# Sampling of a deformable convolution: two groups per product over dense values, and rows dealt to the partitions in steps of four

## The diff under test

The values are held dense, 256 channels a slot. A product takes two neighbouring groups of values (32 channels) and both groups' bands (2 x 56 columns) and so gives a 2 x 2 block of which only the two diagonal parts are wanted. There are 112 products a column in place of 448. ScalarE takes one half with a factor that is 1 or 0 by partition (`sides`), and VectorE adds the other half with the opposite factor (`join`, a new operation). The output of `column` and `yT` have the two channel halves innermost. Image rows are dealt to the 64 partitions of an image with a step of four: a band load of 16 rows goes to partitions a, a+4, a+8, ..., and the value rows are read from DRAM in the matching order. The mask has eight buffers in place of four.

```diff
 def pieces():
-    for b in range(2):
-        for p0 in range(0, APART, PIECE):
+    for a in range(STEP):          # STEP = APART // PIECE
+        for b in range(2):
+            p0 = a * PIECE
             y0, y1 = max(0, p0 - SPAN + 1), min(SIDE, p0 + PIECE)
-            yield b, p0, y0, y1
+            yield b, a, p0, y0, y1
+def comb(b, a):
+    return slice(b * APART + a, (b + 1) * APART, STEP)
...
-        v_sb = sb("v", [P, RING, GROUPS, 2 * GC])
+        v_sb = sb("v", [P, RING, C])
+        sides = sb("sides", [P, 2])
...
-        mask = sb("mask", [PIX, 4, KG])
+        mask = sb("mask", [PIX, COLS, KG])
...
-        yT = sb("yT", [P, 2, KC, PIX])
+        yT = sb("yT", [P, 2, PIX, KC])
...
+        def half_of(q, t):
+            return y_ps[:, q % 2, :, t * KC * SIDE:(t + 1) * KC * SIDE]
+        def turned(q):
+            return yT[:, q % 2].rearrange("p (b y) c -> p b (y c)", b=2)
...
-                    sp.dma_start(v_sb[b * APART:(b + 1) * APART, slot, :, 0:GC],
-                                 bass.AP(xp.tensor, first, [[C, APART], [GC, GROUPS], [1, GC]])).then_inc(v_ready[slot], 16)
+                    sp.dma_start(v_sb[b * APART:(b + 1) * APART, slot], bass.AP(xp.tensor, first, [[C, PIECE], [PIECE * C, STEP], [1, C]]))\
+                        .then_inc(v_ready[slot], 16)
...
-                    sp.dma_start(band[b * APART + p0:b * APART + p0 + PIECE, q % 2, y0:y1].rearrange("p y e -> p (y e)"),
+                    sp.dma_start(band[comb(b, a), q % 2, y0:y1].rearrange("p y e -> p (y e)"),
                                  bass.AP(sheets.tensor, first, [[LINE, PIECE], [1, (y1 - y0) * ROW]])).then_inc(band_ready[q % 2], 16)
...
-            pool.memset(v_sb[:], 0.0).then_inc(emptied, 1)
...
-                wait(v, approved, g - 3)
+                wait(v, approved, g - COLS + 1)
...
+            def join(g, q):            # VectorE, once a column, ahead of scale and the taps
+                v.wait_ge(y_halved, g + 1)
+                v.scalar_tensor_tensor(out=turned(q), in0=half_of(q, 1), scalar=sides[:, 1:2], in1=turned(q), op0=ALU.mult,
+                                       op1=ALU.add).then_inc(y_taken, 1)
...
-                act.activation(yT[:, q % 2].rearrange("p c (b y) -> p b c y", b=2),
-                               y_ps[:, q % 2, :, 0:KC * SIDE].rearrange("p b (c y) -> p b c y", c=KC), ACT.Copy).then_inc(y_taken, 1)
+                act.activation(turned(q), half_of(q, 0), ACT.Identity, scale=sides[:, 0:1]).then_inc(y_halved, 1)
...
-                for odd in range(2):
-                    for dx in range(SPAN):
-                        for b in range(2):
-                            for s in range(P // (2 * GC)):
-                                group = c * (GROUPS // KC) + 2 * s + odd
-                                at = (2 * group - odd) * GC
-                                rows = slice(b * APART, b * APART + WIDE)
-                                ins = pe.matmul(y_ps[2 * GC * s:2 * GC * (s + 1), q % 2, b, c * SIDE:(c + 1) * SIDE],
-                                                v_cols[rows, (q + dx) % RING, at:at + 2 * GC],
-                                                band[rows, q % 2, :, dx * GROUPS + group],
-                                                start=(c == 0 and odd == 0 and dx == 0), stop=(odd == 1 and dx == SPAN - 1),
-                                                skip_group_check=True)
+                for dx in range(SPAN):
+                    for b in range(2):
+                        rows = slice(b * APART, (b + 1) * APART)
+                        for s in range(P // (2 * GC)):
+                            group = c * (GROUPS // KC) + 2 * s
+                            at = dx * GROUPS + group
+                            to = y_ps[2 * GC * s:2 * GC * (s + 1), q % 2, b, 0:2 * KC * SIDE].rearrange("p (t y c) -> p c t y", t=2, c=KC)
+                            ins = pe.matmul(to[:, c],
+                                            v_sb[rows, (q + dx) % RING, group * GC:(group + 2) * GC],
+                                            band[rows, q % 2, :, at:at + 2].rearrange("p y g -> p g y"),
+                                            start=(c == 0 and dx == 0), stop=(dx == SPAN - 1), skip_group_check=True)
```

More of the change, by code:

```diff
@@ L254, in _ @@
             for s in range(SHEETS):
-                for b, p0, y0, y1 in pieces():
+                for b, a, p0, y0, y1 in pieces():
                     for e0 in range(y0 * ROW, y1 * ROW, 2 * MARGIN * C):
@@ L524 @@
 PIECE = 16
+STEP = APART // PIECE
 LINE = SIDE * ROW
@@ L546, in places, with dcn_sample @@
     return np.concatenate([own, np.broadcast_to(rest, (PIX, rest.size))], 1).astype(np.float32)
-def dcn_sample(nc, xp, om, reach, sheets, far_y, x, out, w_out, b_out, gain, bias, factor, ident, place, limit=float(REACH)):
+def dcn_sample(nc, xp, om, reach, sheets, far_y, x, out, w_out, b_out, gain, bias, factor, ident, place, halves, limit=float(REACH)):
     xv = x.rearrange("(h r g j) c -> h g r (j c)", h=2, r=PIX, g=CHUNKS)
@@ L643, in dcn_sample @@
         approved = sem("approved")
+        y_halved = sem("y_halved")
         y_taken = sem("y_taken")
@@ L655, in dcn_sample @@
         g_dma = sem("g_dma")
-        WLOADS = 8
+        WLOADS = 9
         BANDS = len(list(pieces()))
@@ L775, in _ @@
                              (gain_bc[:], row_bc(gain, PIX)), (bias_bc[:], row_bc(bias, PIX)), (fac_bc[:], row_bc(factor, PIX)),
-                             (reach_sb[:], reach), (place_sb[:], place)):
+                             (reach_sb[:], reach), (place_sb[:], place), (sides[:], halves)):
                 sp.dma_start(dst, src).then_inc(w_ready, 16)
@@ L779, in _ @@
                 load_om(g, g)
-            sp.wait_ge(emptied, 2)
+            sp.wait_ge(emptied, 1)
             spread_out(0, 0)
@@ L873, in general @@
                 for c in range(4):
-                    then(pool.tensor_tensor(g_w[:, c], g_w[:, c], mask[:, q % 4], ALU.mult))
+                    then(pool.tensor_tensor(g_w[:, c], g_w[:, c], mask[:, q], ALU.mult))
                 then(pool.tensor_scalar(g_low[:, 0], g_low[:, 0], float(h * WIDE + 1), float(2 * WIDE), ALU.add, ALU.mult))
@@ L911, in general @@
                         for p0 in range(0, P, PIECE):
-                            pool.dma_start(yT[p0:p0 + PIECE, q % 2, c], bass.AP(far_y.tensor, c * P + p0, [[1, PIECE], [C, PIX]]))\
+                            pool.dma_start(yT[p0:p0 + PIECE, q % 2, :, c], bass.AP(far_y.tensor, c * P + p0, [[1, PIECE], [C, PIX]]))\
                                 .then_inc(g_dma, 16)
@@ L948, in centre @@
                 v.wait_ge(maxed, g + 1)
-                wait(v, approved, g - 3)
-                v.tensor_tensor(mask[:, q % 4].rearrange("p (k g) -> p k g", g=GROUPS),
+                wait(v, approved, g - COLS + 1)
+                v.tensor_tensor(mask[:, q].rearrange("p (k g) -> p k g", g=GROUPS),
                                 om_sb[:, q % 4, 2 * KG:OM].rearrange("p (k g) -> p k g", g=GROUPS), spread(most_g[:], TAPS),
@@ L956, in sum_up @@
                 v.wait_ge(exped, g + 1)
-                v.tensor_reduce(total[:], mask[:, q % 4].rearrange("p (k g) -> p g k", g=GROUPS), AX.X, ALU.add).then_inc(summed, 1)
+                v.tensor_reduce(total[:], mask[:, q].rearrange("p (k g) -> p g k", g=GROUPS), AX.X, ALU.add).then_inc(summed, 1)
             def invert(g, q):
@@ L965, in divide @@
                 v.wait_ge(inverted, g + 1)
-                dst = mask[:, q % 4].rearrange("p (k g) -> p k g", g=GROUPS)
+                dst = mask[:, q].rearrange("p (k g) -> p k g", g=GROUPS)
                 v.tensor_tensor(dst, dst, spread(total[:], TAPS), ALU.mult).then_inc(masked, 1)
@@ L973, in weigh @@
                 wait(v, built, (g - 1) * TAPS)
-                v.tensor_tensor(hatm[:, q % 2], hat[:, q % 2, :, KG:2 * KG], spread(mask[:, q % 4], SH), ALU.mult)\
+                v.tensor_tensor(hatm[:, q % 2], hat[:, q % 2, :, KG:2 * KG], spread(mask[:, q], SH), ALU.mult)\
                     .then_inc(weighted, 1)
@@ L1035, in body @@
                     do(peak, 3)
+                    do(centre, 3)
+                    do(join, -1)
                     do(scale, -4)
-                    do(centre, 3)
                     do(add_x, -4)
@@ L1064, in _ @@
             walk(body)(v)
+            join(NCOL - 1, COLS - 1)
             for g in range(NCOL - 4, NCOL):
@@ L1091, in exp @@
                 act.wait_ge(centred, g + 1)
-                act.activation(mask[:, q % 4], mask[:, q % 4], ACT.Exp).then_inc(exped, 1)
+                act.activation(mask[:, q], mask[:, q], ACT.Exp).then_inc(exped, 1)
             def clear(g):
@@ L1143, in project @@
                 for c in range(KC):
-                    ins = pe.matmul(o_ps[0:PIX, q % 2, 0:C], yT[:, q % 2, c], wo_sb[:, c], start=(c == 0), stop=(c == KC - 1))
```

(19 more changed lines are left out.)

## The computation

```python
xp = x @ w_in + b_in
offset = x1 @ w_off + b_off
mask = softmax((x1 @ w_mask + b_mask).reshape(B, H, W, G, K))      # G = 16 groups, K = 9 taps
px = gx + dx + off[..., 0]; py = gy + dy + off[..., 1]
for cx, cy in ((x0, y0), (x0 + 1, y0), (x0, y0 + 1), (x0 + 1, y0 + 1)):
    wgt = (1 - abs(pxf - cx)) * (1 - abs(pyf - cy))
    acc = acc + (wgt * valid)[..., None] * take_along_axis(xg, idx)  # idx = cy * W + cx
y = (acc * mask).sum(taps)
out = y @ w_out + b_out                                              # then layer norm, gain, residual
```

## Baseline

| what | value |
|---|---|
| time before, median of 3 | 7958.25 us (7948.61 to 7962.72) |
| the profiled execution, time | 7953.78 us |
| its span | 7952.2 us |
| busy: PE, DVE, ACT, POOL | 5574.4, 4618.3, 3087.9, 2065.4 us |
| matmuls of the whole program | 91858, of which 50176 are those of `column` |
| 1800 to 2200 us, in the sampling stage: DVE, ACT, POOL, PE busy | 221.85, 121.50, 209.08, 189.91 us |
| the same stretch: granted clock, share of the DMA engines, GB/s | 0.62, 0.71, 108 |

### Profiler output for the unedited kernel

How to read it: one execution, slowest core, us unless ns; L and a number is a source line. 1 busy time by engine, 2 the same in 40 slices (tenths; PEclk the granted TensorE clock), 3 DMA queues, 4 the chain that set the end, 5 groups by cost and what they waited for, 6 DMA issues and landing times. The chain is left out here.

```text
span 7952.2 us, 229960 instructions
## 1 busy us (share of the span) xinstructions
PE 5574.4 (70%) x91858; PEld 4449.7 (56%) x91858; DVE 4618.3 (58%) x9755; ACT 3087.9 (39%) x6093; POOL 2065.4 (26%) x1847
## 2 busy tenths in 40 slices
PE   5763444444445465777776998845888888886999
PEld 3442333333333343444445997633777777775999
DVE  5774555555555556555554665312666666665666
ACT  2332323223233211555553222201666666664222
POOL 2554545555545422100110111000111111111111
PEclk7875656666656588999998999877999999998999
DMA  3226767777667622000001111355000000001111
GB/s 98 85 71 93 108 108 108 112 109 108 106 104 111 107 76 79 25 22 22 24 24 36 42 42 40 53 104 109 14 15 15 15 15 16 15 15 27 43 42 38
DMA packets 654080, 476.48 MB, mean 60 GB/s; under 512 B 487044, under 2 KB 608553, under 8 KB 643003
## 3 DMA queue, kind: packets, MB, share of 16 engines
q1 hardware_dynamic: 653307, 466.06, 30.2%
HBM read 297.07 MB, written 181.69 MB: 60 GB/s over the span
## 5 line engine op out<-in xcount | busy, mean ns | idle before, releaser
L1158 PE MATMUL sa_y_ps<-sa_band,sa_v 62*32 62x56 f32 x50176 | 805.2, 280 | 1161.1 <-issue 782.2
L1158 PEld LDWEIGHTS sa_y_ps<-sa_band,sa_v 62*32 62x32 f32 x50176 | 689.2, 132 | 1309.1 <-issue 1307.3
L812 POOL TENSOR_TENSOR sa_part<-sa_hat,sa_hatm 112x400 f32<-112x400 f32 x1008 | 1053.3, 1082 | 1001.2 <-DVE sa_hatm L974 1001.2
L985 DVE TENSOR_TENSOR sa_wt_ps<-sa_wt_ps,sa_part 112x400 f32<-112x400 f32 x1008 | 580.9, 576 | 587.6 <-ACT sa_wt_ps L1097 567.8
L1112 ACT ACTIVATE sa_yT<-sa_y_ps 128x224 f32<-128x224 f32 x112 | 40.1, 358 | 1483.4 <-PE sa_y_ps L1158 1483.4
L1548 ACT ACTIVATE m_hT<-m_hp,m_b 128x448 f32<-128x448 f32 x504 | 320.4, 636 | 751.9 <-PE m_hp L102 542.2
L100 PE MATMUL m_yp<-m_w_high,m_h_high 128*112 128x256 f32 x1792 | 506.7, 283 | 0.0
L102 PE MATMUL m_yp<-m_w_high,m_h_low 128*112 128x256 f32 x1792 | 502.9, 281 | 0.0
L101 PE MATMUL m_yp<-m_w_low,m_h_high 128*112 128x256 f32 x1792 | 502.7, 281 | 0.0
L100 PE MATMUL sp_g_ps<-sp_x_high,sp_wq_high 128*128 128x260 f32 x1176 | 403.2, 343 | 122.6 <-ACT sp_kB L2936 107.2
L2779 POOL TENSOR_TENSOR sp_rstd<-sp_mv,sp_half 128x1 f32<-128x1 f32 x98 | 54.0, 551 | 1290.4 <-DVE sp_mv L2829 1290.4
(11 more groups left out here) (249 smaller groups left out, 14209.9 us busy)
## 6 DMA issues: line engine op xcount, KB each, us to landing
sa_band<-sheets SPq DMA_DIRECT2D x448, 154.0 KB
sheets<-sa_wt SPq DMA_DIRECT2D x224, 171.5 KB
sa_band<-sheets SPq DMA_DIRECT2D x224, 112.0 KB
m_xt<-one SPq DMA_DIRECT2D x56, 448.0 KB
two<-m_yo SPq DMA_DIRECT2D x56, 448.0 KB
sa_band<-sheets SPq DMA_DIRECT2D x224, 98.0 KB
om<-fr_oms SPq DMA_DIRECT2D x14, 1512.0 KB, 6.9
sa_om<-om SPq DMA_DIRECT2D x112, 189.0 KB, 6.9
```

Of the source, the lines that this page charges most:

```text
L812: pool.tensor_tensor(part[:, two, k].rearrange("p s (t g) -> p s t g", g=GROUPS), gx.to_broadcast(shape), gy.to_broadcast(shape), ALU.mult ...
L985: v.tensor_tensor(patch(k), patch(k), part[:, q % 2, k], ALU.add).then_inc(tapped, 1)
L1158: ins = pe.matmul(y_ps[2 * GC * s:2 * GC * (s + 1), q % 2, b, c * SIDE:(c + 1) * SIDE], v_cols[rows, (q + dx) % RING, at:at + 2 * GC], ban ...
```

## A guess before measuring

The prediction took the loop of last tap, evict, clear, hats, exp, softmax, patches and taps to bound the kernel at 12.8 us a column: 112 x (18.9 - 12.8) = 683 us saved, so 7275 us, range 7130 to 7450.

## Measured

Faster: a run takes 6.0% less time than it did.

The kernel after the change took 7479.66 us (median of 4 runs, 7474.97 to 7488.27) against 7956.89 us before. The ratio is 0.9402, with a 95% interval of 0.9386 to 0.9418: faster by 6.0%, 477 us. The forecast of 7275 us (7130 to 7450) was too low.

A forecast was written before the change was run, and what follows sets the result against it.

The forecast's parts named there:

- a trip over two columns: Evict, write table, read back, load values, multiply: said to set the pace before, falling to 7 to 8 us a column.
- the length of SyncE's queue: SyncE's own issuing with the wait for the written table, put at 11 to 12 us a column.
- the stores of every fourth column: Stores issued by SyncE, said to disturb its issuing of 11 to 12 us; no size given.
- the loop of VectorE, ScalarE and GpSimd: Last tap, evict, clear, hats, exp, softmax, patches, taps: said to set the end; patches started 12.33 us apart, pace taken 12.8.
- TensorE's share: TensorE's part of a column: 14.3 us to about 4 plus one gap of 2, with products 448 to 112, streamed columns halved.
- That wait: TensorE's waiting for values, 2.8 us a column before, expected to go along with 5 to 7 us of packet time.
- The transfers: Queue's packets, 12.9 us a column, 68%: 5 to 7 us expected to go as 64 B pieces become 1 KB.
- transfer-bound pace of about 11: Pace a column, about 11 us, that the prediction gave after shortening the two-column trip to 7 to 8 us.
- The join: Added work on VectorE, about 0.7 us, mostly in its wait for exp.
- The way to a slower kernel: Loads to partitions in steps of four land later, trip grows 5 us net, 21 us a column, about 8200 us; slower 0.02.

## Afterwards

### Why the prediction was too low, point by point

**The main cause of the gain is the pairing: half of the matmul instructions went, and with them the pauses of TensorE between them.** Pairing alone, put into the kernel before, made it 294 us faster (ratio 0.9631); undoing only the pairing in the kernel after cost 243 of the 477 us, though the products then were slower than before as well (9.0 against 7.1 us a column). Before, TensorE paused 6.9 us a column inside its products (369.3 us in 166 pauses from 1200 to 2200 us); with the pairing, alone or with the rest, 0.1 us or less. The products themselves fell from 7.1 to 5.9 us a column in the same stretch. Dense value rows (one run of 1 KB a row in place of 16 of 64 B) alone gave 83 us, since SyncE then waited for the evicted table instead, 4.9 us a column in place of 2.6. Dense rows with the step of four gave 270 us while the products were as before; on top of the pairing the two, with the join and the new layout, gave 183 us together, nearly all of it without the step (with the step alone undone the kernel took 7505.76 us, and its ratio can't be told from that of the change).

**Two chains, and the longer one counts.** One is a trip over two columns: evict the table behind the eviction of the products, write it, read it back, load the values, multiply. The other is SyncE's queue of issues. Before, SyncE waited for the evicted table 2.6 us a column, so the trip held it. Pairing cuts 8 us out of a trip, from 14.0 us of products and pauses to 6.1, and 4 us a column could come of it; 2.5 did (18.77 to 16.24 us), because there the queue, with no wait for the eviction left, was the chain. That the trip held the kernel before is read from this wait and from how it moved in the runs; no run shortened the trip and nothing else. Dense rows shortened the queue: from before to after, the issue of the om load (offsets and mask) behind the values fell from 4.0 us to 0.4, and the two value issues by about 1 us. That is why the parts do not simply add.

**The step that failed: the length of SyncE's queue, with the stores at nothing.** The prediction named the queue, put it at 11 to 12 us a column, said that the stores of every fourth column "disturb" it without giving them a price, and took 12.8 us as the pace, from the loop of the computing engines. The pace was 14.5 us, and the queue fills it. Summed from the timeline and the waits of 1200 to 2200 us after the change, over 68.9 columns: bands 5.4, values 1.5, om 0.4, table 1.0, stores 1.6, loads of x 0.1, wait for the written table 2.5, wait for stores before their buffer is loaded again 0.9, wait for the eviction 0.1. That is 13.5 us, and the rest is the 0.2 to 0.3 us between one issue and the next. The term at fault is the stores, which the prediction mentioned and put at nothing: they cost 2.5 us a column, 1.6 of issuing and 0.9 of waiting for them, and 14.5 less these is 12.0 us, an estimate. One issue of up to 5.5 us every fourth column is most of the 1.6. It is that of a store of 3 rows, behind two stores of 53 rows that move one packet at a time. With the 53 rows split into 48 and 5 the pace fell to 12.45 us and the time by 267 us, to a ratio of 0.9066. This shows the queue with its stores to be the chain after the change. That 12.45 lies near the prediction's 12.8 does not bear out its reason for 12.8, the loop of VectorE, ScalarE and GpSimd: what holds the pace there was not tested. The issuing part of the term stood in the trace before, in SyncE's timeline:

```profile
1682.40 6.87 SPq L738 DMA_DIRECT2D one<-sa_res  x4
```

The eight band issues also grew, from 4.1 to 5.4 us a column, since to partitions in steps of four one takes 0.69 us in the mean and without the step 0.56; the prediction gives no parts for its 11 to 12 us, so what it took for them can't be said.

**TensorE's share: right in sum by luck, wrong in its parts.** The prediction let the streamed columns fall by half, to about 4 us of products with one pause of 2. The streamed columns do not fall at all: 224 products of 56 before, 112 products of 112 after, 12544 either way. The products took 7.19 us a column before (805.2 over 112) and 5.97 after (668.3), at a granted clock of 0.63 and 0.74 between 1200 and 2200 us; and no pause stayed. TensorE's part of a column was forecast at about 6 us and came to 6. The pace didn't hang on it, since TensorE waits for values 7.2 us a column after. That wait was forecast to go; it grew from about 3 us, because the values come at the queue's pace.

**The transfers: right in sum by luck, wrong in the cause.** The 64 B runs were said to cost 5 to 7 us a column of the transfers' time; it fell by 6.0, from 12.8 to 6.8. (The "transfer-bound pace of about 11" follows from no term of the prediction: 12.8 less 6 is about 7.) But dense rows alone took off 2.3 us, and the step of four 3.4 (10.2 without it, 6.8 with it, same bytes). The prediction saw the step only as a risk. It is a trade: landing 5.1 to 3.0 us for a band piece, at 0.13 us more for each issue. While the two-column trip set the pace it was worth 187 us (together with the order in which the pieces are issued), and once the queue did, 30 us at most. The Trainium skill, "SBUF — State Buffer", section "Door 1: The DMA port swizzle", has it that bits 2 to 4 of a partition's number choose a cluster of ports and bit 6 one of its two. Worked out from that, 16 neighbouring partitions as they are loaded here reach four ports, and 16 in steps of four reach eight. The landing times of the bands agree with it. A value load goes to the same 64 partitions either way, so the rule by itself does not account for its 5.2 and 2.3 us; no run here shows the ports.

**The loop of VectorE, ScalarE and GpSimd** did not set the end, as the prediction took it to: after the change GpSimd still waits 322.6 us in 1000 for its input (4.7 us a column), and the split store, which touches none of the three, sped the kernel up. The join was forecast at 0.7 us and took 0.44. The way to a slower kernel, later landings in partitions in steps of four, was the wrong way round: they came earlier.

### What to carry to other kernels

When a queue of one engine issues all transfers, add up its issues and its waits as one does for a computing engine, the rare ones too (here 6.5 us every fourth column), before a pace is forecast. The long issue need not be that of the slow transfer: here it was a small store behind it. When several terms of a loop are cut at once, ask which of the loops each belongs to: what is taken from the one that doesn't hold the end only lengthens a wait, as with the dense rows alone. And count what a product streams, not only how many products there are.

### What was not expected of the hardware

- In the kernel after, stores of 53 rows of 4 KB were issued in at most 0.45 us each, but their packets moved one at a time: a group of 112 rows took 18.1 us to move, and the small store behind two of them up to 5.5 us to issue. With 48 and 5 rows in place of 53 the group moved in 3.5 us and no issue took over 1.2 us between 1200 and 2000 us. The Trainium skill, "DMA: Bandwidth & Descriptors", section "Why a DMA increments its semaphore by 16 and not by 1", says that a transfer is spread over the largest number of DMA engines up to 16 that divides the size of the slowest dimension on both of its sides; 53 is a prime and gets one, 48 gets 16. The packets agree: 1.05 of them under way at a time in the one case, 7.3 in the other. Why an issue behind such stores waits is not shown.
- The load of om (189 KB) took 3.6 us (median) to issue behind two loads of 64 B runs, and 0.35 us behind the same bytes in runs of 1 KB.
- TensorE paused about three times a column, 2.2 us each, with 448 matmul records a column, and hardly ever with 224. With the transfers' share down from 57.6% to 42.3% (dense rows, without and with the step) a pause shortened from 2.1 to 1.8 us. The packets say what a pause waits for. The profile has a queue of kind "instruction" with packets of 16 KB; from 1200 to 2200 us, in the kernel before and with the pairing alone:

```profile
q8 instruction: 195, 3.19, 1.7%
q8 instruction: 120, 1.97, 1.0%
```

  In the kernel before 132 of 164 pauses came 256 TensorE records (loads and matmuls) after the one ahead of them, and eight in ten ended between 1.3 and 1.7 us after the end of a packet of this queue (for moments drawn at random, 0.5 to 5.8 us). So these times tell that TensorE waits there for the fetch of its instructions; no run changed the fetch alone. That the other transfers make the fetch slower fits the packets' median times, 1.43 us before, 1.24 with dense rows and 1.11 with dense rows and the step, beside pauses of 2.2, 2.1 and 1.8 us; that part is argued.
